# Other places in the engines' orders for weight splits, an expert's low part, value projections and slot statistics in an attention and mixture-of-experts kernel

**Trace summary.** One profiled execution on the slowest core, in us unless ns is written; L12 is line 12 of the kernel. 1 busy time (PEld: TensorE's weight loads), 2 busy tenths in 40 slices (PEclk: granted clock), 3 DMA queues, 4 the chain that ended last, 5 costly groups with the idle time before them and its releaser, 6 DMA issues.

```text
span 227.8 us, 4019 instructions; the slowest of 8 cores (225.7 to 227.8 us)
## 1 busy us (share of the span) xinstructions
PE 206.4 (91%) x1428; PEld 186.0 (82%) x1428; DVE 154.8 (68%) x326; ACT 132.9 (58%) x317; POOL 68.5 (30%) x71
## 2 busy tenths in 40 slices
PE   7987689999889999999999999882989999998984
PEld 7976578999769999999999999640668898888973
DVE  0737975973666627887766678668496687876774
ACT  2436424463154769976776677741367799885171
POOL 8590009000005210032112224595015346750000
PEclk9999979999999999999999999979796799999999
DMA  5589997400092002979999999982000000000001
GB/s 126 139 234 183 232 378 257 53 0 0 3 253 115 0 3 66 283 236 201 279 309 293 275 234 311 186 155 40 0 3 1 0 1 3 0 0 3 0 1 49
DMA packets 9174, 27.96 MB, mean 123 GB/s; under 512 B 2242, under 2 KB 5890, under 8 KB 6530
## 3 DMA queue, kind: packets, MB, share of 16 engines
q1 hardware_dynamic: 5698, 23.70, 35.0%
q0 software_dynamic: 2560, 3.15, 10.7%
q10 hardware_dynamic: 896, 0.85, 1.4%
HBM read 25.33 MB, written 0.26 MB: 112 GB/s over the span
## 4 chain that ended last, share of the span: by engine, by line
PE 63%; DVE 19%; issue 5%; POOL 4%; DMA 4%; ACT 3%; DVEq 0%; POOLq 0%; ACTq 0%
PE bank L452 29%; PE bank L752 7%; PE bank L573 6%; DMA b_sb<-in_b 4%; PE bank L352 4%; PE bank L473 3%; PE bank L704 3%; DVE x L1242 2%; PE bank L836 2%; PE bank L777 2%; DVE x_norm_v L440 2%; POOL eo_s L387 1%; DVE prob_lo L384 1%; POOL ex L396 1%; PE bank L833 1%
## 5 line engine op out<-in xcount | busy, mean ns | idle before, releaser
L396 POOL TENSOR_TENSOR ex<-ex,row_inv 128x512 f32<-128x512 f32 x20 | 20.8, 1042 | 35.1 <-DVE row_inv L381 35.0
L452 PE MATMUL bank<-slots_sb,ring 128*128 128x128 f32 x256 | 29.9, 275 | 0.0
L452 PEld LDWEIGHTS bank<-slots_sb,ring 128*128 128x128 f32 x256 | 29.3, 192 | 0.0
L387 POOL TENSOR_TENSOR eo_s<-eo_raw,eo_s 128x256 fp32r<-128x256 f32 x8 | 10.5, 1317 | 50.5 <-ACT eo_s L1084 50.5
L752 PE MATMUL bank<-w_s,h_s 128*128 128x256 f32 x192 | 24.9, 286 | 0.1
L752 PEld LDWEIGHTS bank<-w_s,h_s 128*128 128x128 f32 x192 | 23.4, 191 | 0.3 <-issue 0.3
L363 ACT ACTIVATE ex<-bank,neg_max 128x256 f32<-128x256 f32 x40 | 18.6, 471 | 7.8 <-DVE neg_max L375 7.6
L1073 ACT ACTIVATE ex<-bank,b_sb 128x128 f32<-128x128 f32 x64 | 18.1, 383 | 7.7 <-PE bank L452 7.7
L375 DVE TENSOR_REDUCE neg_max<-bank 128x2 f32<-128x512 f32 x20 | 13.8, 692 | 10.1 <-PE bank L836 7.1
L384 DVE TENSOR_TENSOR w_s<-ring,w_s 128x1024 fp32r<-128x1024 f32 x16 | 19.4, 1219 | 0.8
L1032 ACT ACTIVATE w_s<-ring 128x1024 fp32r<-128x1024 f32 x16 | 16.9, 1062 | 4.4 <-PE bank L752 4.4
(11 more groups left out here) (213 smaller groups left out, 503.9 us busy)
## 6 DMA issues: line engine op xcount, KB each, us to landing
ring<-in_w SPq DMA_DIRECT2D x16, 1024.0 KB, 11.5
k_both<-k POOLq DMA_DIRECT2D x8, 256.0 KB, 6.4
kv_raw<-in_w_kv SPq DMA_DIRECT2D x2, 768.0 KB, 12.5
slot_raw<-in_slots SPq DMA_DIRECT2D x1, 1024.0 KB, 6.8
b_sb<-in_b POOLq DMA_DIRECT2D x8, 128.0 KB, 8.4
ring<-in_w_q SPq DMA_DIRECT2D x1, 1024.0 KB, 16.0
ring<-in_w_out SPq DMA_DIRECT2D x1, 1024.0 KB, 13.9
ring<-in_wf SPq DMA_DIRECT2D x1, 768.0 KB, 16.6
```

Source lines behind the costliest of these rows:

```text
L396: nc.gpsimd.tensor_tensor(ex[:, u % 4, :, :], ex[:, u % 4, :, :], row_inv[:, u % 4, :].unsqueeze(2).to_broadcast([P, 2, N]), ALU.mult).the ...
L452: last = nc.tensor.matmul(dst, l, r, start=i == 0, stop=i == len(prods) - 1)
```

**Timings so far.**

| what | value |
|---|---|
| median of the runs | 229.59 us |
| lowest of the runs | 229.02 us |
| the profiled execution, its own time | 229.65 us |
| its span on the slowest core | 227.8 us |
| TensorE busy | 206.4 us (91%) |
| VectorE busy | 154.8 us (68%) |
| ScalarE busy | 132.9 us (58%) |
| GpSimd busy | 68.5 us (30%) |

**Computes.**

```python
x = x + L0_xattn(layernorm(x), ctx, mask)        # softmax(q k^T) v, then Wo

def soft_moe(x):                                 # on layernorm(x)
    xn, sn = rmsnorm(x, gamma), rmsnorm(slot_embeds, gamma_s)
    logits = einsum('bnd,esd->bnes', xn, sn)
    dispatch = softmax(logits, axis=n)
    combine = softmax(logits.reshape(b, n, e * s), axis=-1)
    slots = einsum('bnd,bnes->besd', xn, dispatch)
    h = gelu(einsum('besd,edh->besh', slots, w1) + b1)
    eo = einsum('besh,ehd->besd', h, w2) + b2
    return einsum('bmd,bnm->bnd', eo, combine)

x = x + soft_moe(layernorm(x))
x = x + L1_xattn(layernorm(x), ctx)              # w_q, w_k, w_v, w_out, b_out
x = x + channel_mix(layernorm(x))                # sigmoid(xr W_r) * (relu(xk W_k)^2 W_v)
```

**Modification.** The change moves work and removes none. In the first attention, TensorE makes the projections k1 to k3 and q1 to q3 in later steps (k3 goes to bank T0, q3 to bank G), the values v0 and v1 are copied later on ScalarE, VectorE takes the slot statistics from step 7 instead of 3, and the slot transposes snT0 to snT3 with their halves go from steps 10, 13, 15, 17 to 17, 19, 21, 23. At the end of the experts, ScalarE makes the high half of the query weights behind expert 5 instead of expert 6, VectorE their low half behind expert 6 instead of behind the last; the last expert's low half is VectorE's instead of GpSimd's; GpSimd's low half of the output weights waits until the second layernorm is done; and of the value projection vp0 one of two products is put behind the last combination.

```diff
--- before.py
+++ after.py
@@ -60,8 +60,8 @@
 TASKS = {
     "kc0": (G, 1, 1), "kc1": (Y, 1, 1), "xT": (T0, 1, 0), "v0": (O0, 1, 0), "qc0": (T1, 1, 1), "v1": (O1, 1, 0),
     "k0": (G, 1, 1), "q0": (Y, 1, 0), "qc1": (T0, 1, 1), "k1": (G, 1, 1), "q1": (Y, 1, 0), "k2": (T1, 1, 1),
-    "q2": (G, 1, 0), "m0": (Y, 1, 1), "k3": (G, 1, 1), "q3": (Y, 1, 0), "m1": (Y, 1, 1),
-    "snT0": (G, 1, 1), "m2": (Y, 1, 1), "snT1": (G, 1, 1), "snT2": (G, 1, 1), "m3": (Y, 1, 1), "snT3": (G, 1, 1),
+    "q2": (G, 1, 0), "k3": (T0, 1, 1), "m0": (Y, 1, 1), "q3": (G, 1, 0), "m1": (Y, 1, 1), "m2": (Y, 1, 1),
+    "m3": (Y, 1, 1), "snT0": (G, 1, 1), "snT1": (G, 1, 1), "snT2": (G, 1, 1), "snT3": (G, 1, 1),
     "kp0": (T0, 1, 1), "kp1": (T1, 1, 1), "kp2": (O0, 1, 1), "kp3": (O1, 1, 1), "rT": (G, 1, 1),
     "logit00": (Y, 1, 0), "logit10": (G, 1, 0), "logit01": (Y, 1, 0), "logit11": (G, 1, 0),
     "vp0": (T0, 1, 1), "vp1": (T1, 1, 1), "vp2": (O0, 1, 1), "zT": (Y, 1, 1), "vp3": (O1, 1, 1),
@@ -70,7 +70,7 @@
 
 ACT_ORDER = [t for t in TASKS if TASKS[t][1]]
 DVE_ORDER = [t for t in TASKS if TASKS[t][2]]
-for name, late in (("v0", "q1"), ("v1", "k2")):
+for name, late in (("v0", "m0"), ("v1", "q3")):
     ACT_ORDER.remove(name)
     ACT_ORDER.insert(ACT_ORDER.index(late) + 1, name)
 DVE_ORDER.remove("rT")
@@ -293,6 +293,7 @@
         w1_hi, w1_lo = sem("w1_hi"), sem("w1_lo")
         h_ready, gelu_done, h_hi_made, h_lo_made = sem("h_ready"), sem("gelu_done"), sem("h_hi_made"), sem("h_lo_made")
         w2_hi, w2_lo, w2_used = sem("w2_hi"), sem("w2_lo"), sem("w2_used")
+        eo_last = sem("eo_last")
         eo_part, eo_made, eo_hi_made, eo_lo_made = sem("eo_part"), sem("eo_made"), sem("eo_hi_made"), sem("eo_lo_made")
         ct_ready, ct_hi, ct_lo, comb_done = sem("ct_ready"), sem("ct_hi"), sem("ct_lo"), sem("comb_done")
         x2_made, x2_biased = sem("x2_made"), sem("x2_biased")
@@ -550,7 +551,8 @@
                 pe.wait_ge(head_row_made, 1)
                 pe.wait_ge(g_lo, lo_of(f"m{n // GH}"))
             if n < 2:
-                pe.wait_ge(g_lo, lo_of(("qc1", "k2")[n]))
+                pe.wait_ge(g_lo, lo_of(("k3", "k2")[n]))
+                pe.wait_ge(g_hi, hi_of(("k3", "k2")[n]))
             at_least(pe, exp_ready, n - 1)
             for t in range(NT):
                 last = products(halves(bank(T0 + n % 2))[:, t, :], [
@@ -615,18 +617,16 @@
                     pe_scores0(pe, n)
                 if n == 0:
                     pe_qc(pe, 1)
-                if n in (0, 2):
-                    pe_qk0(pe, "k", n // 2 + 1)
-                if n in (1, 3, 5):
-                    pe_qk0(pe, "q", n // 2 + 1)
+                if n in (1, 3, 4):
+                    pe_qk0(pe, "k", (1, 3, 4).index(n) + 1)
                 if n in (4, 8, 12, 16):
                     pe_max(pe, n // 4 - 1)
-                if n == 4:
-                    pe_qk0(pe, "k", 3)
+                if n in (2, 3, 5):
+                    pe_qk0(pe, "q", (2, 3, 5).index(n) + 1)
                 if 0 <= n - 6 < H:
                     pe_shifted0(pe, n - 6)
-                if n in (10, 13, 15, 17):
-                    pe_snT(pe, (10, 13, 15, 17).index(n))
+                if n in (17, 19, 21, 23):
+                    pe_snT(pe, (n - 17) // 2)
                 if 0 <= n - 8 < H:
                     pe_heads0(pe, n - 8)
                 if n == 18:
@@ -643,12 +643,15 @@
                 last = products(halves(dst)[:, i, :], [(kv_raw[:, 0, c, cols], ctxT[:, c, :]) for c in range(2)])
             last.then_inc(g_ready, 1)
 
-        def pe_vp(pe, j):
+        def pe_vp(pe, j, chunks=range(2)):
 
             t, half = j % 2, j // 2
             dst = pe_task_begin(pe, f"vp{j}")
             tt, m = slice(t * P, t * P + P), slice(half * 512, half * 512 + 512)
-            products(dst, [(ctxT[:, c, tt], kv_raw[:, 1, c, m]) for c in range(2)]).then_inc(g_ready, 1)
+            for c in chunks:
+                last = nc.tensor.matmul(dst, ctxT[:, c, tt], kv_raw[:, 1, c, m], start=c == 0, stop=c == 1)
+            if 1 in chunks:
+                last.then_inc(g_ready, 1)
 
         def pe_logit(pe, name):
 
@@ -769,7 +772,10 @@
                 if e == 0:
                     pe.wait_ge(g_hi, hi_of("logit11"))
                 pe.wait_ge(ct_lo, e + 1)
-                pe.wait_ge(eo_lo_made, e + 1)
+                if e < E - 1:
+                    pe.wait_ge(eo_lo_made, e + 1)
+                else:
+                    pe.wait_ge(eo_last, 1)
                 for t in range(NT):
                     tt = slice(t * P, t * P + P)
                     for i, (l, r) in enumerate(terms(combT[:, e % 2, 0, tt], combT[:, e % 2, 1, tt],
@@ -790,8 +796,9 @@
                     combine(e - 1)
 
             pe.wait_ge(gelu_done, E * HT)
-            pe_vp(pe, 0)
+            pe_vp(pe, 0, (0,))
             combine(E - 1)
+            pe_vp(pe, 0, (1,))
             pe_vp(pe, 1)
             pe.wait_ge(eo_made, E)
             pe_vp(pe, 2)
@@ -999,9 +1006,8 @@
             for name in ("kc1", "xT", "qc0", "k0", "q0"):
                 act_hi(act, name)
             for n in range(H + 6):
-                for name in {0: ("qc1", "k1"), 1: ("q1", "v0"), 2: ("k2", "v1"), 3: ("q2",), 4: ("m0", "k3"), 5: ("q3",),
-                             8: ("m1",), 10: ("snT0",), 12: ("m2",), 13: ("snT1",), 15: ("snT2",), 16: ("m3",),
-                             17: ("snT3",)}.get(n, ()):
+                for name in {0: ("qc1",), 1: ("k1",), 2: ("q1",), 3: ("k2", "q2"), 4: ("k3", "m0", "v0"), 5: ("q3", "v1"),
+                             8: ("m1",), 12: ("m2",), 16: ("m3",), 17: ("snT0",), 19: ("snT1",), 21: ("snT2",)}.get(n, ()):
                     act_hi(act, name)
                 if 0 <= n - 6 < H:
                     act_exp0(act, n - 6)
@@ -1032,6 +1038,7 @@
             nc.scalar.activation(w2_s[:, 0, m, :], slot_view(slot_of(e), 1, HT)[:, m, :], ACT.Copy).then_inc(w2_hi, 1)
 
         def act_dispatch(act):
+            act_hi(act, "snT3")
             act_hi(act, "kp0")
             act_hi(act, "kp1")
             act_hi(act, "kp2")
@@ -1097,7 +1104,7 @@
                 if e == E - 1:
                     act.wait_ge(eo_part, E)
                     act_split1(act, "wo")
-                if e == E - 2:
+                if e == E - 3:
                     act_split1(act, "wq")
 
         def act_heads1(act, p):
@@ -1262,18 +1269,19 @@
             for n in range(H + 8):
                 if n < H:
                     dve_max0(dve, n)
-                for name in {0: ("qc1", "k1"), 2: ("k2",), 4: ("m0", "k3"), 8: ("m1",), 10: ("snT0",), 12: ("m2",),
-                             13: ("snT1",), 15: ("snT2",), 16: ("m3",), 17: ("snT3",)}.get(n, ()):
+                for name in {0: ("qc1",), 1: ("k1",), 3: ("k2",), 4: ("k3", "m0"), 8: ("m1",), 12: ("m2",), 16: ("m3",),
+                             17: ("snT0",), 19: ("snT1",), 21: ("snT2",), 23: ("snT3",)}.get(n, ()):
                     dve_task_lo(dve, name)
                 if n in (12, 16, 20):
                     dve_heads0(dve, n // 4 - 3)
-                if 3 <= n < 3 + PAIRS:
-                    dve_slot_stats(dve, n - 3)
-                if 4 <= n < 4 + PAIRS:
-                    dve_slot_moments(dve, n - 4)
-                if n in (7, 8, 9):
-                    for k in range(4 * (n - 7), min(4 * (n - 7) + 4, SLOT_STEPS)):
-                        dve_slot_norm(dve, k)
+                if 7 <= n < 7 + PAIRS:
+                    dve_slot_stats(dve, n - 7)
+                if 8 <= n < 8 + PAIRS:
+                    dve_slot_moments(dve, n - 8)
+                if n in (11, 13, 14):
+                    k = 4 * (11, 13, 14).index(n)
+                    for step in range(k, min(k + 4, SLOT_STEPS)):
+                        dve_slot_norm(dve, step)
             dve_heads0(dve, GR - 1)
             dve.wait_ge(oproj_done, OG)
             nc.vector.tensor_tensor(x1[:, :, :], halves(bank(S0)), x_in[:, :, :], ALU.add).then_inc(sum_taken, 1)
@@ -1360,7 +1368,11 @@
                                         ALU.add).then_inc(eo_made, 1)
                 if e + 1 < E:
                     w2_lo_of(e + 1, 1)
-            dve_split1(dve, "wq")
+                if e == E - 2:
+                    dve_split1(dve, "wq")
+                if e == E - 1:
+                    dve.wait_ge(eo_hi_made, E)
+                    dve_lo(eo_s[:, e % 2, 1, :], eo_raw[:, e % 2, :], eo_s[:, e % 2, 0, :]).then_inc(eo_last, 1)
 
         def dve_attention1(dve):
             dve.wait_ge(comb_done, E)
@@ -1505,14 +1517,16 @@
                     pool.wait_ge(g_hi, hi_of("kp3"))
                     pool.wait_ge(h_ready, E * HT)
                     pool_k_both(pool, 0)
-                pool.wait_ge(eo_hi_made, e + 1)
-                at_least(pool, comb_done, e - 1)
-                pool_lo(eo_s[:, e % 2, 1, :], eo_raw[:, e % 2, :], eo_s[:, e % 2, 0, :]).then_inc(eo_lo_made, 1)
+                if e < E - 1:
```

(4 more changed lines are left out.)

**Effect.** Run time went down by 3.1%.

The changed kernel takes 221.95 us (median), the kernel before 229.31 us beside it. The ratio is 0.9686, 95% interval 0.9656 to 0.9716: faster by 7.4 us between the medians, or 3.1% by the ratio. In some executions one die runs at a lower clock (one of the four of the kernel before took 249.41 us so), and the ratios here leave such runs out.

The account below looks back on a forecast made before the run. TensorE was taken to bound most of the kernel (206.4 us busy of 227.8). Tail -3 and start -1.6 took 229.6 to 225.0 us, stated as 225.3, range 221 to 229.5.

Parts of the forecast that it names:

- Step 1: Tail, second layernorm: VectorE's two-element steps, held by GpSimd's output-weight split and bias addition, fall to some 0.16 us: -4.3 us.
- Step 2: Tail, behind the layernorm: TensorE runs value projections instead of idling about 4.3 us and restarting at half clock: -1.5 us.
- Step 3: Tail, last experts: ScalarE's query-weight high split, one expert earlier, stalls 3.8 us on the load: loss of 4.3 us.
- way to slower: Query-weight stall empties TensorE, clock halves, start gives only the 1.4 loss, heads run low: about 235 us; over 2% slower: 0.09.
- Step 4: Tail, last expert: its low part moves from GpSimd, 2.25 us, to VectorE, some 0.45: -1.6 us.
- Step 5: First attention: statistics leave VectorE's chain and transposes stop waiting, -3 us, against +1.4 before the last heads' normalisation: -1.6 us.
- the statistics' leaving VectorE's chain: First attention: slot statistics, 0.74 us a pair with 0.23 of moments, leave VectorE's chain; heads some 2 us earlier.
- the clock and the transposes: First attention: slot transposes no longer wait, and a little clock; with the statistics' move, -3 us.
- The cost ahead of the last normalisation: First attention's end: last transpose's low part, 0.87 us, stands ahead of the last heads' normalisation, behind ScalarE's 0.84: +1.4 us.

**Why the direction was right and the size too small.**

**The main cause.** The kernel is faster because GpSimd's low split of the output weights (128 x 2048, 4.5 us) no longer runs beside the second layernorm. Put alone into the kernel before, the one line that makes GpSimd wait took the time from 228.38 to 222.11 us, and the whole change came to 221.95. The new order of the first attention brings its end, x1, 3.7 us earlier, and the early high split of the query weights gives some 3 us back. With that split alone put back behind expert 6, the kernel took 218.59 us where the kernel before took 228.62: the difference of 10.0 us is the 6.3 of the wait and the 3.7 at x1.

**Step 1: the layernorm's small steps end with GpSimd's work, -4.3 us. Right.** Of the TENSOR_SCALARs of two elements, one took 3.44 us before beside GpSimd's split and the next 1.18 beside its addition of the bias; each takes 0.17 after. From the first step of x2, the x with the experts' output, to xn, its normalised form, it was 8.1 us on core 0 and is 3.8. With GpSimd's wait taken out of the changed kernel, the split ran from 144.48 to 149.00 us on one core; BATCH_NORM_STATS2 ran beside it from 145.10 in its usual 0.75 us, and the TENSOR_SCALAR at 146.17 was held until 149.02. The Trainium skill, "SBUF — State Buffer", section "Who interferes with whom", says that tensor_scalar can enter a mode that takes the port pair shared with GpSimd, that whichever engine issues first keeps it for the whole instruction, and that a VectorE instruction with one SBUF input outside those modes is free of it. This trace agrees, by the 2.85 us of the one kind of instruction and the 0.75 us of the other.

**Step 2: TensorE, no longer idle, saves 1.5 us behind the layernorm. Right in kind, too small.** Put alone, the line shortened the way from xn to the end of the second attention by 3.5 us on core 0, from 53.9 to 50.5 (53.94 to 50.47). From core 0 of the kernel before, the restart behind the idle time (timeline), then two stretches of the heads (stretch, its length, busy us and instructions of TensorE, its weight load, VectorE, ScalarE and GpSimd, granted clock, DMA share, GB/s):

```profile
159.15 0.95 PE L467 MATMUL bank<-ident,xn 128*128 128x128 f32 x4 [4.28 <-DVE xn L445]
...
159.89 3.32 PE L452 MATMUL bank<-kv_raw,ctxT_sb 96*128 96x512 f32 x4
```

```profile
171.00:177.00 6.00, 6.00 (x28) 5.01 (x29) 4.00 (x10) 4.64 (x18) 3.47 (x5) 0.67 0.01 1
177.00:182.00 5.00, 5.00 (x28) 4.28 (x28) 3.09 (x6) 4.02 (x12) 1.87 (x2) 0.72 0.00 0
```

The restart accounts for the size predicted: four matmuls of the value projection took 3.32 us there that take 1.88 after the change. The prediction left out the low clock in the heads behind, 0.67 and 0.72 here and 1.00 in both stretches after the change. The Trainium skill, "TensorE: Matmul & The Clock Gate", section "What's actually happening", has the clock at two levels only, 1.2 and 2.4 GHz; a mean of 0.67 over 6 us is then a mixture of both. With the slot statistics put back, the clock was granted at 0.50 from 26 to 30 us on three of the cores, which is the lower of the two levels.

**Step 3: ScalarE's early high split of the query weights, one expert ahead, waits 3.8 us for their load and costs 4.3. Right in the wait; the cost was put some 1 us too high.** On six of the eight cores ScalarE waited, 3.19 to 4.89 us; the load took 15.4 to 17.1 us there and 10.4 and 12.0 on the two cores that did not wait. Those two ended 4 to 7 us earlier. With this split alone put back, all cores came to 214.7 to 215.4 us and the time to 218.59 us, ratio 0.9557 against 0.9686, which makes the cost about 3 us. From x1 to x2 the six cores took 2.8 to 5.0 us more than the 88.3 us that all eight took with the split put back. On core 0, the one with 5.0, the wait also emptied TensorE: idle 4.22 us, then the last product in 5.08 us instead of 3.12. The prediction had that in its way to slower; it happened, and was paid for by the rest.

**Step 4: the last expert's low part on VectorE, -1.6 us. This term did not come.** The part itself became faster, 0.42 us instead of 2.25 on GpSimd. But VectorE's low split of the query weights moved too, from behind the step that takes up the last expert's product to ahead of it. In the kernel with the high split put back, where nothing stalls, that step began 1.95 us after the product's end instead of 0.04, and from x1 to x2 it took 88.3 us, the same as five of the eight cores before the change. On the two cores of the changed kernel that did not wait it was 87.6 us, 0.7 less. From the end of ScalarE's high part to the combination it was 2.5 us on core 0 before (146.36 to 148.84) and is 0.6 (148.84 to 149.44), but that gain was paid for by the later start ahead of it, except where a slow last product hid the split, as on core 0.

**Step 5: the start, -1.6 us. Too small by half.** x1 came 3.8 us earlier on core 0, and with the first attention alone in its old order the kernel took 2.6 us more. The prediction put the statistics' leaving VectorE's chain at 2 us, half of what their four pairs of 0.74 and 0.23 us come to, and added 1 for the clock and the transposes: -3 in all. The first product of probabilities and values began at 27.08 us instead of 30.86 and the last one ended at 52.76 instead of 57.43, so this term was -4.7. The statistics sat in a chain without slack: with them alone put back the time rose by 5.2 us to 227.12, TensorE was busy for 2.01 of the 4 us from 22 to 26 and its clock then fell to 0.50. The cost ahead of the last normalisation was put at +1.4 us; VectorE began it 0.94 us behind the last product's end (52.76 to 53.70), where it was 0.04 before, so this term was +0.9.

**The sum.** Predicted were -4.3 us in all, measured -7.4. On core 0 the missing 3 us are the start (2.2 at x1) and the clock behind the layernorm (2.0), against which the end of the experts lost 4.0 us where the terms of steps 3 and 4 make 2.7.

**What to carry to other kernels.**

A tiny instruction that takes 20 times its usual duration, and ends when another engine's long one ends, is the first thing to move in a kernel: one wait in front of the long instruction was worth 6 us here. When a step moves to another engine to run faster, look at what that engine now does ahead of it: here 1.8 us saved were lost to a 2.3 us split. Before a split of a loaded tensor is pulled forward, compare the load's issue time plus its slowest landing on any core with the time at which the engine would reach it, because the engine's order turns one late load into a wait for everything behind. Count the clock when an idle gap of TensorE closes: of what the wait gave on core 0, 3.5 of 7.8 us came behind the gap.

**What was not expected of the hardware.**

- The same load of 1 MB, issued within 1.2 us on all cores, landed after 10.4 us on one core and 17.1 on two others. The two cores on which it was early ended at 213.4 and 214.0 us, the two on which it was latest at 220.0 and 220.2. One engine's 1.9 us of work, placed within reach of that spread, made the cores differ by 6.8 us. With it one expert later the spans differed by 0.7 us, though the load still landed after 10.6 us on one core and 16.5 on another.
- Putting one cause back can cost more than undoing the whole of its surroundings: the statistics alone 5.2 us, the whole old start 2.6. The granted clock goes with it: between 26 and 30 us it was 0.50 to 0.73 on the eight cores in the first case, 0.90 to 1.00 in the second. At x1 the two differ by 1 us in the mean (61.3 and 60.4 us); where the rest of the 2.6 us between them comes from stays open.
